# Norm steps at other places in a transformer stack of four attentions and four gated stages

**Profiler page.** One profiled execution on the slowest core, in us unless ns is written; L12 is line 12 of the kernel. 1 busy time (PEld: TensorE's weight loads), 2 busy tenths in 40 slices (PEclk: granted clock), 3 DMA queues, 4 the chain that ended last, 5 costly groups with the idle time before them and its releaser, 6 DMA issues.

```text
span 1305.4 us, 26314 instructions
## 1 busy us (share of the span) xinstructions
PE 1087.1 (83%) x10021; PEld 691.4 (53%) x10150; DVE 855.9 (66%) x2193; ACT 739.7 (57%) x1501; POOL 689.0 (53%) x688
## 2 busy tenths in 40 slices
PE   4478988989996899999798987779888969888876
PEld 2235555555654454555465644445555537666765
DVE  3666766767634896445378865558878764664697
ACT  3246665756674642444576646656776746555455
POOL 2246555655685531545376766624454545554366
PEclk9789998999997899999799999988998979989988
DMA  4000100000002100000000000010000000000000
GB/s 164 0 2 18 33 12 23 18 17 18 24 27 39 41 2 1 2 1 1 15 1 1 2 2 2 2 33 1 1 1 1 2 1 1 2 2 1 2 10 26
DMA packets 9352, 17.80 MB, mean 14 GB/s; under 512 B 5004, under 2 KB 5730, under 8 KB 8892
## 3 DMA queue, kind: packets, MB, share of 16 engines
q1 hardware_dynamic: 9228, 16.12, 4.4%
HBM read 14.52 MB, written 1.05 MB: 12 GB/s over the span
## 4 chain that ended last, share of the span: by engine, by line
PE 57%; DVE 22%; POOL 8%; issue 7%; ACT 5%; SPq 1%; DMA 0%; POOLq 0%; another core or an unknown queue 0%; DVEq 0%; ACTq 0%
DVE xn L267 3%; PE ps L1060 3%; PE ps L309 3%; POOL P L1098 3%; PE ps L2161 3%; DVE mx L1277 2%; PE ps L2151 2%; PE ps L2152 2%; PE ps L2150 2%; PE ps L1340 2%; PE ps L738 2%; PE ps L1268 2%; PE ps L1342 2%; DVE mx L752 2%; POOL work L2450 2%
## 5 line engine op out<-in xcount | busy, mean ns | idle before, releaser
L1098 POOL TENSOR_TENSOR P<-P 128x512 bf16<-128x512 f32 (+1 forms) x304 | 354.4, 1179 | 237.9 <-ACT P L1081 236.1
L1078 ACT ACTIVATE P<-ps 128x512 bf16<-128x512 f32 (+1 forms) x272 | 161.5, 594 | 85.1 <-PE ps L886 34.8
L1081 ACT ACTIVATE P<-ps 128x512 f32<-128x512 f32 (+1 forms) x272 | 161.8, 595 | 21.2 <-POOL P L1098 21.0
L1277 DVE TENSOR_REDUCE mx<-ps 128x1 f32<-128x589 f32 x128 | 96.6, 767 | 74.7 <-PE ps L1271 73.0
L752 DVE TENSOR_REDUCE mx<-ps 128x6 f32<-128x462 f32 x144 | 79.9, 579 | 55.0 <-PE ps L742 32.6
L2360 POOL TENSOR_SCALAR work<-work 128x512 f32<-128x512 f32 x36 | 35.0, 971 | 97.4 <-DVE work L2318 97.4
L2027 POOL TENSOR_TENSOR work<-work 128x512 bf16<-128x512 f32 x48 | 55.8, 1162 | 46.7 <-ACT work L2000 46.4
L267 DVE TENSOR_SCALAR xn<-x,mv,rstd 128x128 f32<-128x128 f32 x128 | 67.2, 585 | 17.1 <-POOL rstd L283 17.1
L281 POOL TENSOR_TENSOR veps<-mv,epst 128x4 f32<-128x4 f32 x40 | 8.0, 199 | 113.4 <-DVE mv L257 113.4
L1268 PE MATMUL ps<-work,xh 128*128 128x512 bf16 x123 | 48.9, 400 | 21.6 <-DVE mx L1277 11.2
L2398 PE MATMUL ps<-fh,xh 128*128 128x128 bf16 x256 | 49.8, 235 | 15.7 <-DVE x L2527 13.1
(11 more groups left out here) (445 smaller groups left out, 3882.3 us busy)
## 6 DMA issues: line engine op xcount, KB each, us to landing
work<-in_fw SPq DMA_DIRECT2D x12, 503.0 KB, 3.5
pw<-in_pw SPq DMA_DIRECT2D x1, 2240.0 KB, 9.4
attn<-in_selB SPq DMA_DIRECT2D x4, 308.0 KB, 3.7
x<-in_x SPq DMA_DIRECT2D x1, 1024.0 KB, 5.1
attn<-in_g SPq DMA_DIRECT2D x1, 1024.0 KB
out_x<-x SPq DMA_DIRECT2D x4, 256.0 KB, 2.2
attn<-in_g SPq DMA_DIRECT2D x1, 512.0 KB
V<-in_selA SPq DMA_DIRECT2D x1, 308.0 KB, 3.3
```

What stands on the lines that cost most here:

```text
L1078: nc.scalar.activation(Ph[n % 3][0:rows, :], src, ACT.Exp, **kw)
L1081: nc.scalar.activation(Pf[n % 2][0:rows, :], src, ACT.Exp, **kw).then_inc(s["ex"], 1)
L1098: nc.gpsimd.tensor_tensor(Pl[n % 3][0:rows, :], Pf[n % 2][0:rows, :], Ph[n % 3][0:rows, :], ALU.subtract).then_inc(s["pl"], 1)
L1277: nc.vector.tensor_reduce(mx[:, q, h:h + 1], ps[:, p:p + 512 + KC], AX, ALU.max).then_inc(L[0]["mx"], 1)
```

**Old kernel.**

- median of 3 runs: 1309.27 us (1307.53 to 1309.47)
- profiled execution, its own time: 1307.21 us
- span of the profiled execution: 1305.4 us
- PE busy: 1087.1 us (83%)
- DVE busy: 855.9 us (66%)
- ACT busy: 739.7 us (57%)
- POOL busy: 689.0 us (53%)
- granted TensorE clock, mean: 0.94 of full
- chain that ended last, by engine: PE 57%, DVE 22%, POOL 8%, issue 7%, ACT 5%

**Task.**

```python
x = x + L0_xattn(ctx, layernorm(x), ...)          # 8 heads of 64
x = x + L0_ffn(layernorm(x), ...)                 # 8 experts, top 2
x = x + L1_xattn(layernorm(x), ctx, ...)          # 16 heads of 8
x = x + L1_ffn(layernorm(x), ...)
x = x + L2_xattn(layernorm(x), ctx, ...)          # 16 heads of 8: "the second 8-wide attention"
x = x + L2_ffn(layernorm(x), ...)                 # 8 experts + 1 shared, y = W2 (g*sigmoid(1.702 g)*(l+1)): "the second gated stage"
x = x + L3_xattn(layernorm(x), ctx, ln_gamma, ...)# 16 heads of 64: "the last attention"; it norms its input once more,
                                                  # with gamma and beta, so its norm is double
x = x + L3_ffn(layernorm(x), ...)                 # 16 experts, top 6

def layernorm(x):
    m, v = mean(x, -1), var(x, -1)
    return (x - m) / sqrt(v + 1e-5)
# attention: scores = q k^T * scale, softmax over 77 keys (maximum taken off first), times v, times w_out
```

**Change tried.** Three places. At the end of the second gated stage the second scaling of norm 6 of batch 2, its transposes and its two ScalarE and one GpSimd steps move into the beginning of the last attention: the scaling behind the shift of the maxima, the transposes behind the first three scores, the rest behind unit 2. In the last attention the norm steps of each batch are laid over more heads (the scaling in two halves, one head apart; transposes at head 9 for 6, ScalarE at 11 for 8, GpSimd's remainder at 12 for 10). In the second 8-wide attention the scaling and the transposes stand one unit later, the ScalarE steps two units and the remainder one. Eighteen matmuls without a use of their result (`pe_keep_clock`) are added at the start of the last attention: 12 between the maxima, 4 before and 2 after the shift. The whole diff:

```diff
--- before.py
+++ after.py
@@ -257,16 +257,17 @@
                 last = nc.vector.bn_aggr(mv[:, j, :], stats[:, j, :])
             last.then_inc(var, 1)
 
-        def dve_scale(dve, m, second=False):
+        def dve_scale(dve, m, second=False, parts=range(QT)):
             rs, out_, n = (N["rstd2"], N["xn2"], m["n2"]) if second else (N["rstd"], N["xn"], m["n"])
             dve.wait_ge(rs, n + 1)
             if not second and not m["first"]:
                 dve.wait_ge(N["tp"], m["n"])
             src = xn[:, :, :] if second else x[:, m["b"], :, :]
-            for j in range(QT):
+            for j in parts:
                 last = nc.vector.tensor_scalar(xn[:, j, :], src[:, j, :], mv[:, j, 0:1], rstd[:, j:j + 1],
                                                ALU.subtract, ALU.mult)
-            last.then_inc(out_, 1)
+            if j == QT - 1:
+                last.then_inc(out_, 1)
 
         def dve_norm(dve, m):
             dve_stats(dve, m)
@@ -711,6 +712,8 @@
             late = {2 if b > 1 else 3: norm_of(3, b - 1)} if b else {}
             return {0: norm_of(2, b + 2), **late} if b < 2 else late
 
+        LAG = {1: (2, 3, 5, 6), 2: (3, 4, 7, 7)}
+
         def norm_ahead(l):
 
             return norm_of(2, 1) if l == 1 else norm_of(4, B - 1)
@@ -809,9 +812,12 @@
                         pe.wait_ge(F[3]["c"], 1)
                 pe_out_chunk(pe, s, b, c, 8, "wo3")
 
+            pe_keep_clock(pe, 4, spare=3)
             pe_shift(pe, s, 0)
+            pe_keep_clock(pe, 2, spare=3)
             for u in range(3):
                 scores(u)
+            pe_norm(pe, norm_behind(B - 1))
             for u in range(U3):
                 b, h = divmod(u, 16)
                 if h == 13:
@@ -833,7 +839,7 @@
                 if h == 3 and b == B - 1:
                     pe.wait_ge(done, B * 6 + b)
                     pe_router(pe, 3, 0)
-                if h == 6:
+                if h == 9:
                     if b == B - 1:
                         pe.wait_ge(F[3]["c"], 1)
                     pe_norm(pe, norm3(b))
@@ -932,10 +938,10 @@
                     project(b - 1)
                 for j in dense_steps(l, b, t):
                     pe_max(pe, l, b + 1, j)
-                if t - 3 in m:
+                if t - LAG[l][1] in m:
                     if b:
                         pe.wait_ge(done, B * 2 * l + b)
-                    pe_norm(pe, m[t - 3])
+                    pe_norm(pe, m[t - LAG[l][1]])
                 if t == 6 and b < B - 1:
                     shift(b + 1)
                 if l == 2 and b == B - 1 and t == NT - 2:
@@ -965,8 +971,8 @@
                         act_norm(act, norm_ahead(l))
                     if t == 2 and b:
                         copy_out(b - 1)
-                    if t - 5 in m:
-                        act_norm(act, m[t - 5])
+                    if t - LAG[l][2] in m:
+                        act_norm(act, m[t - LAG[l][2]])
                     if t == 8 and b < B - 1:
                         act_shift(act, s, b + 1)
             if l == 2:
@@ -997,8 +1003,8 @@
                         dve_shift(dve, s, b + 1, 16, 12)
                     for j in dense_steps(l, b, t):
                         dve_max(dve, l, b + 1, j)
-                    if t - 2 in m:
-                        dve_scale(dve, m[t - 2])
+                    if t - LAG[l][0] in m:
+                        dve_scale(dve, m[t - LAG[l][0]])
                     if t == 1 and b:
                         residual(b - 1)
                 if l == 2 and b == B - 1:
@@ -1028,10 +1034,10 @@
                     pool_parts(pool, s, 0, b * NT + t, SEGS[t][0])
                     if b == 0 and t == 2 and l == 2:
                         pool_low(pool, norm_ahead(l))
-                    if t - 2 in m:
-                        pool_rstd(pool, m[t - 2])
-                    if t - 6 in m:
-                        pool_low(pool, m[t - 6])
+                    if t - LAG[l][0] in m:
+                        pool_rstd(pool, m[t - LAG[l][0]])
+                    if t - LAG[l][3] in m:
+                        pool_low(pool, m[t - LAG[l][3]])
 
         def pe_shift(pe, s, b):
 
@@ -1085,11 +1091,13 @@
                 b, h = divmod(u, 16)
                 nx = norm3(b)
                 pool_parts(pool, L[3], 0, u, KC)
-                if h == (0 if b == 0 else 4):
+                if u == 2:
+                    pool_low(pool, norm_behind(B - 1))
+                if h == (5 if b else 2):
                     pool_rstd(pool, nx)
-                if h == 2 and nx["double"]:
+                if h == 7 and nx["double"]:
                     pool_rstd(pool, nx, True)
-                if h == 10:
+                if h == 12:
                     pool_low(pool, nx)
 
         def pool_parts(pool, s, n0, n, rows):
@@ -1111,12 +1119,14 @@
                 b, h = divmod(u, 16)
                 act.wait_ge(s["sT"], u + 1)
                 act_exp(act, s, 0, u, KC, src=bank(2 + u % 3, S, KC))
+                if u == 2:
+                    act_norm(act, norm_behind(B - 1))
+                if h == 11:
+                    act_norm(act, norm3(b))
                 if h >= 11:
                     copy_out(b * 8 + h - 11)
                 if h < 3 and b:
                     copy_out(b * 8 + h - 3)
-                if h == 8:
-                    act_norm(act, norm3(b))
                 if h == 7 and b == B - 1:
                     act_exp_logits(act, 3, 0)
                 if h == 14 and b < B - 1:
@@ -1146,8 +1156,6 @@
             for u in range(B * 16):
                 b, h = divmod(u, 16)
                 nx = norm3(b)
-                if h == 0 and b == 0:
-                    dve_stats(dve, nx)
                 if b < B - 1 and h == 12:
                     dve_shift(dve, s, b + 1, 16, 12)
                 if b:
@@ -1158,14 +1166,15 @@
                 if h == 2 and b:
                     dve.wait_ge(Z["op"], s["cb"] + 8 * b)
                     dve_res(dve, 3, s, b - 1)
+                if h == (3 if b else 0):
                     dve_stats(dve, nx)
-                if h == 1 and b == 0:
-                    dve_scale(dve, nx)
+                first = 6 if b else 3
+                if h in (first, first + 1):
+                    dve_scale(dve, nx, parts=(0, 1) if h == first else (2, 3))
+                if h == 5 and nx["double"]:
                     dve_stats(dve, nx, True)
-                if h == 3 and b == 0:
-                    dve_scale(dve, nx, True)
-                if h == 4 and b:
-                    dve_scale(dve, nx)
+                if h in (7, 8) and nx["double"]:
+                    dve_scale(dve, nx, True, (0, 1) if h == 7 else (2, 3))
                 if b == B - 1 and h == 5:
                     dve_chain3_shift(dve, 0)
                 if b == B - 1 and h == 9:
@@ -2206,7 +2215,6 @@
                     pe_prep_step(pe, 3, STEPS3[g])
                 if g >= 2:
                     pe_down2(pe, g - 2)
-            pe_norm(pe, norm_behind(B - 1))
             pe_down2(pe, G2 - 2)
             pe_down2(pe, G2 - 1)
 
@@ -2257,7 +2265,6 @@
                     act_prep_step(act, 3, STEPS3[g])
             for g in range(G2 - 3, G2):
                 act_scale2(act, g)
-            act_norm(act, norm_behind(B - 1))
 
         def dve_chain2_shift(dve, b):
 
@@ -2335,7 +2342,7 @@
                     dve_scale(dve, nx)
                     if nx["double"]:
                         dve_stats(dve, nx, True)
-                if u == 8 and nx["double"]:
+                if u == 8 and nx["double"] and b < B - 1:
                     dve_scale(dve, nx, True)
                 if g in STEPS3:
                     dve_prep_step3(dve, STEPS3[g])
@@ -2371,7 +2378,6 @@
                     pool_low(pool, norm_behind(b - 1))
             for g in range(G2 - 3, G2):
                 add_output(g)
-            pool_low(pool, norm_behind(B - 1))
 
 
         SPLIT3 = [e for e in range(16) if e % 2 == 0 or e == 7]
@@ -2673,6 +2679,7 @@
                         for j in range(12):
                             dve_max(dve, i, 0, j)
                         dve_shift(dve, L[i], 0, NH[i], 12)
+                        dve_scale(dve, norm_behind(B - 1), True)
                     if i in (1, 2):
                         dve_dense(dve, i)
                     elif i == 0:
@@ -2702,6 +2709,7 @@
                     if i == 3:
                         for j in range(12):
                             pe_max(pe, i, 0, j)
+                            pe_keep_clock(pe, 1, spare=3)
                     if i in (1, 2):
                         pe_dense(pe, i)
                     elif i == 0:
```

**Outcome.** The kernel now needs 0.67% less time.

| | before | after |
|---|---|---|
| median | 1309.37 us (1307.53 to 1309.81) | 1299.45 us (1297.91 to 1301.29) |
| profiled execution, its own time | 1307.21 us | 1301.29 us |
| span of the profiled execution | 1305.4 us | 1299.5 us |

The ratio of the times is 0.9933, with a 95% interval of 0.992 to 0.9946: 9.9 us less by the medians, between 7 and 10.5 us by the interval. The two profiled executions are 5.9 us apart, since the one of after is the slowest of its four.

A forecast was written before the change was run, and what follows sets the result against it. No engine was taken as full: instruction order sets the time, through where norm steps hold TensorE. Terms 3.9 - 1 + 3 + 1 + 1.5 + 3 - 2.4 + 2 = 11 us, discounted by one, gave 1299 us, range 1291 to 1307.

The forecast's parts named there:

- sum of 11 us: All places together: 3.9 - 1 + 3 + 1 + 1.5 + 3 - 2.4 + 2 = 11 us saved, discounted by one.
- the clock with 1 us in the first batch: Last attention, batch 3's double norm: score matmul at the lower clock, 0.43 us against 0.22; 1 us saved.
- TensorE's wait of 3.69 us for a scaling: End of second gated stage: with the transposes moved, projections start at 1044.5 instead of 1048.4, 3.9 us saved.
- The moved scaling: Start of the last attention: the scaling falls behind the shift, beside scores, and was expected to be hidden there.
- The moved ScalarE and GpSimd steps: First heads of the last attention: these steps, moved from the gated stage's end, cost about 1 us.
- The added matmuls: Start of the last attention: they give another 1.5 us, by matmul durations of 0.43 and 0.22 us.
- The double norm of the last attention's first batch: Heads 0 to 3, almost 7 us in about two heads: spreading it saves 3 us, plus 1 us of clock.
- 0.6 at heads 9 to 11: Last attention: transposes at head 9 and ScalarE's steps at 11 precede the first output projection; 2.4 us lost over four batches.
- Halves of the scaling: Last attention, three later batches: half a scaling takes 2.30 us on the chain; splitting saves 1 us each, 3 in all.
- The second 8-wide attention, one unit later: Norm steps in the second 8-wide attention: one unit more frees half of TensorE's idle time there, 2 us saved.
- the 1.34 us before the transposes: Second 8-wide attention: TensorE's idle time before the norm's transposes, coming back in three batches; half was to be freed.

**Why the prediction held, and where its steps missed.**

The forecast was 1299 us from 1309.3, by a sum of 11 us less one as a discount; measured were 1299.45 us, 9.9 less. The total fits, but three of its terms were mis-sized and one had the wrong sign, and they offset each other. That the total came within 0.5 us is luck.

The main cause of the gain: the norm's scaling on VectorE and what hangs on it no longer stand in one piece ahead of what TensorE needs next, at the end of the second gated stage and in the last attention. Of the 8.0 us that the trace is shorter from the second 8-wide attention on, the last attention has 5.9 and the end of the gated stage 5.2, and 3.4 were given back in and behind the second 8-wide attention. With the last attention changed alone the kernel took 1303.36 us where before took 1307.20 (ratio 0.9973, 0.9964 to 0.9983). With the end of the gated stage changed alone the trace is 3.7 us shorter, while the times say 0.9994 (0.9985 to 1.0003); for that part the size in the whole time stays uncertain.

The two places gain in different ways. At the end of the gated stage a wait is gone: with the steps moved and no matmuls added, the stretch to the first exponential took 16.41 us for 20.37. In the last attention TensorE stood idle as long as before, 17.0 us over the four batches for 16.7, and was busy 129.9 us for 136.0, at a granted clock of 1.00 in every batch where it had 0.92, 0.96, 0.92 and 1.00. The prediction had counted the clock with 1 us in the first batch and nothing in the others. A higher clock with the old order brought nothing, though (one trace of each kernel): in a kernel with the last attention as before the third batch took 41.87 us at a clock of 0.96, and before it took 41.57 at 0.92. With the new order it took 40.07 at 0.96 and 39.33 at 1.00. So the new order gives 1.8 us at the same clock, and the clock adds 0.7. That the shorter single waits (at most 1.32 us in the second and third batch, where it had been 2.19) kept the clock up is likely, but no run shows it alone, and none held the clock in the last attention by added matmuls.

1. The end of the gated stage, where TensorE's wait of 3.69 us for a scaling, and the transposes behind it, were to go from in front of the projections: 3.9 us foreseen. From the projections' input to their end it was 7.5 us and is 3.6, as foreseen. It is made up otherwise, though: the projections still wait 0.34 and 1.21 us for the gated stage's own DVE steps, and run at the upper clock, eight in 1.16 us, where sixteen took 3.56. The moved scaling was hidden, as expected: it took 1.11 us and ended 2.8 us ahead of its transposes.

2. The moved ScalarE and GpSimd steps were to cost 1 us in the first heads. With this part changed alone the first batch of the last attention was 1.1 us longer. The size is as foreseen; how much of it is theirs isn't shown, as the moved transposes (0.60 us on TensorE) stand in the same heads.

3. The added matmuls: 1.5 us foreseen, from durations of 0.43 us at the lower clock and 0.22 at the upper. Measured 2.7 us: with the 18 taken out the stretch to the first exponential was 1.2 us longer and the first batch 1.5. Without them TensorE stood between its matmuls for the maxima, at a granted clock of 0.61 and then 0.67; with them both stretches had 1.00. The Trainium skill, "TensorE: Matmul & The Clock Gate", section "Part 1: The HAM clock gate", has an idle array fall to the lower clock and a busy one rise to the upper; these two traces agree.

4. The double norm of the last attention's first batch was to give 4 us when spread over more heads, less 0.6 at heads 9 to 11. With the last attention changed alone the batch was 0.1 us longer. Beside the part at the end of the gated stage the spread gave 1.7 us (33.92 us without it, 32.26 with it), and the changed kernel keeps 0.6 of that behind the 1.1 of the point above. In the changed kernel head 9 was reached 5.7 us earlier, counted from the first exponential, but there TensorE waited 0.92 us for the second half of the scaling, did the transposes, waited 0.88 us at head 10 for ScalarE, and lost most of the lead. This term missed by 1.7 to 3.5 us: it counted what leaves the early heads and not what the norm's end meets later.

5. Halves of the scaling: 1 us in each of the three later batches foreseen, less 0.6 in each for the norm steps at heads 9 and 11, so 1.2 us in all. Measured net 0.5, 2.2 and 2.5 us, 5.3 in all. The cost stood as expected (0.70 us of wait before the first projection in these batches); the new order gave far more. With each scaling done whole at the same heads the four batches took 156.0 us for 146.9, so the halves are worth 9.1 us between these two traces, at a clock of 0.95, 1.00, 0.92 and 0.95 for 1.00 in all; in the second batch, at 1.00 in both, they are worth 1.4 us. With the scaling whole at its old heads, and the same end of the gated stage, the four batches took 154.2 us, so the later places alone lose 1.9. What makes a whole scaling dear is in the durations: over the whole trace of before, one quarter of it takes 0.34 us when GpSimd does nothing and 0.98 us on average when it overlaps a GpSimd operation, so a whole one beside back-to-back differences took 3.81 us, in which neither quotients nor maxima came out. In the third batch before, TensorE stood 1.13 us behind it, and 2.19 us just ahead of it, for the maximum that stood behind the residual and the norm's statistics; the prediction didn't count this second wait, which the change also split (1.32 and 0.67 us). In the fourth batch, at 1.00 in both, TensorE was idle 1.7 us less and busy 0.8 less. The Trainium skill, "SBUF — State Buffer", section "Who interferes with whom", has VectorE in its two-port modes and GpSimd take one shared port pair in turns, each blocking the other for a whole instruction. The traces agree: next to four GpSimd operations of 4.49 us in a row, four scalings took 4.50 us.

6. The second 8-wide attention, one unit later: 2 us less foreseen, 2.0 us more measured, and 1.3 more in the gated stage behind. About 0.7 of these 1.3 are its first matmuls, six at the lower clock for three without the move; the rest wasn't followed up. Put back alone, the two stages returned to 88.07 and 183.33 us, though the whole kernel, with a lower clock in its last attention, took 1299.20 us, no clear gain over the 1299.45 of the changed one. This is the step whose mechanism failed: the prediction read the 1.34 us before the transposes as time that one more unit would fill. But the transposes start 0.10 us behind the end of the scaling, before and after: TensorE waits for the scaling wherever it stands, and its length depends on how busy GpSimd is. In the last batch it grew from 3.65 to 4.50 us. With only ScalarE's and GpSimd's steps late the stage took 90.06 us, the same loss: ScalarE, no longer stopped by the norm, fed GpSimd one more difference beside each scaling, and the scalings took 2.86, 2.86 and 4.50 us for 1.94, 1.94 and 3.65. ScalarE's late steps also held the exponentials behind them, and how the loss is shared isn't settled. I held the transposes next to the shift for the cause before that run; it showed that they aren't needed for it. With all steps late the scalings of the two middle batches hardly grew (2.07 us), but TensorE stood 1.87 us for 1.33; no run had the scaling and transposes late alone.

By stages, against the sum of 11 us: from the end of the gated stage through the first batch 7.8 us were foreseen and 5.8 measured, for the three later batches 1.2 and 5.3, for the second 8-wide attention and what follows it 2 less and 3.4 more. With the 0.4 us of the rest that makes the 8 us by which the trace is shorter, within the interval of the measured times (7 to 10.5). A total that comes true by such a sum is worth less than its nearness says.

**What to carry to other kernels.**

Where a VectorE step shares its time with GpSimd, take its length from rows beside a busy GpSimd, and cut it into pieces with the work that TensorE waits for in between; moving it later without cutting it made things worse here (156.0 us for the four batches against 154.2 at the old places). Before a step is moved away from an engine, ask what that engine will do in the freed time, and whom that slows. When steps are spread over more units, look where the last of them lands: a lead of 5.7 us at head 9 was worth 0.6 us at head 15. And when a stage gets shorter, see whether the engine waits less or its clock is higher, before the gain is put down to a wait.

**What the runs showed of the hardware.**

One 128x128 f32 scaling on VectorE takes 0.34 us alone, and beside GpSimd 0.98 us on average and up to 1.44, while a 128x462 maximum read from PSUM takes 0.63 us in both cases. Eighteen matmuls whose results nobody reads held the granted clock at 1.00 instead of 0.61 to 0.67, and with them their stretch and the batch behind it took 2.7 us less. The same code of the last attention got a mean clock of 1.00 in its third and fourth batch in one trace and 0.96 and 0.95 in another, which cost it 2.0 us. Stages from the second 8-wide attention on, with the same code and clock, repeated to about 0.1 us over eight traces, while the untouched part ahead of it moved by up to 5.8 us, more than most of the effects that single parts of the change had.
